# The second layer norm of an attention and mixture-of-experts block: normalised on ScalarE in one step, scaled and shifted while it leaves PSUM, and finished aside for the scatter

**Profiler page.** How to read it: one execution, slowest core, us unless ns; L and a number is a source line. 1 busy time by engine, 2 the same in 40 slices (tenths; PEclk the granted TensorE clock), 3 DMA queues, 4 the chain that set the end, 5 groups by cost and what they waited for, 6 DMA issues and landing times.

```text
span 332.5 us, 5977 instructions
## 1 busy us (share of the span) xinstructions
PE 269.7 (81%) x1665; PEld 208.8 (63%) x1666; DVE 232.9 (70%) x900; ACT 165.1 (50%) x518; POOL 204.8 (62%) x255
## 2 busy tenths in 40 slices
PE   3896988898989888888967999999999999883000
PEld 3274456574857466655735899889999888772000
DVE  0466659898889968997798755645454777663990
ACT  4043282367435572278223456565565766653540
POOL 6703214856786586838756765556656687774981
PEclk9998999999999999999996999999999999999555
DMA  7929300115626346932156974556558788869692
GB/s 258 345 65 365 101 2 17 66 49 174 198 73 191 98 142 208 298 84 81 64 155 197 267 205 154 157 162 185 166 168 235 223 275 257 257 208 346 233 360 105
DMA packets 41436, 59.78 MB, mean 180 GB/s; under 512 B 5092, under 2 KB 29880, under 8 KB 41404
## 3 DMA queue, kind: packets, MB, share of 16 engines
q1 hardware_dynamic: 34312, 39.91, 41.2%
q0 software_dynamic: 6528, 17.90, 15.2%
q10 hardware_dynamic: 564, 1.59, 1.4%
HBM read 33.57 MB, written 25.80 MB: 179 GB/s over the span
## 4 chain that ended last, share of the span: by engine, by line
PE 40%; DVE 34%; DMA 10%; issue 5%; ACT 3%; POOL 3%; SPq 1%; POOLq 0%; DVEq 0%; ACTq 0%
PE bank L1253 12%; PE bank L914 6%; PE bank L1263 6%; DMA p_win<-slots 5%; PE bank L1110 3%; DVE h_sb L1396 3%; DVE bank L1776 3%; DVE st L1370 3%; DMA ys<-pt_win,row_i 2%; PE bank L1051 2%; DMA ht<-in_L_attn_x_dram 2%; PE bank L957 2%; PE bank L1076 2%; PE bank L1130 2%; DVE xs L1418 2%
## 5 line engine op out<-in xcount | busy, mean ns | idle before, releaser
L609 POOL DMA_INDIRECT slots<-h_sb,slot_i x64 | 63.4, 991 | 31.6 <-DVE slot_i L1467 16.3
L1253 PE MATMUL bank<-ht,v_wide 128*128 128x128 f32 x576 | 77.1, 277 | 0.4 <-DVE xs L1418 0.4
L1253 PEld LDWEIGHTS bank<-ht,v_wide 128*128 128x128 f32 x576 | 71.0, 194 | 0.7 <-DVE xs L1418 0.6
L664 POOL DMA_INDIRECT ys<-pt_win,row_i x40 | 38.8, 971 | 23.6 <-ACT pt_win L692 18.9
L1765 DVE TENSOR_TENSOR act_t<-bank,sg 128x128 f32<-128x128 f32 x72 | 20.8, 289 | 37.9 <-ACT sg L861 37.6
L692 ACT ACTIVATE ht<-bank 128x256 f32<-128x256 f32 x104 | 39.7, 381 | 14.6 <-PE bank L914 14.0
L1263 PE MATMUL bank<-w_dn,act_t 128*128 x144 | 43.4, 383 | 0.9 <-DVE act_t L1765 0.8
L664 POOL DMA_INDIRECT ys<-y_more,row_i x32 | 31.1, 972 | 17.7 <-ACT y_more L692 16.1
L1110 PE MATMUL bank<-w_route,ht 128*128 128x272 f32 x128 | 37.5, 417 | 5.0 <-ACT ht L692 2.5
L914 PE MATMUL bank<-ident,p_win 128*128 128x128 f32 x198 | 36.4, 279 | 3.7 <-DMA p_win<-slots 2.2
L914 PEld LDWEIGHTS bank<-ident,p_win 128*128 128x128 f32 x198 | 26.0, 143 | 19.4 <-issue 6.3
(11 more groups left out here) (263 smaller groups left out, 516.3 us busy)
## 6 DMA issues: line engine op xcount, KB each, us to landing
p_win<-slots SPq DMA_DIRECT2D x67, 129.0 KB, 2.3
slots<-pads SPq DMA_DIRECT2D x28, 129.0 KB, 4.8
xs<-in_L_attn_x_dram SPq DMA_DIRECT2D x3, 1024.0 KB
wmod_sb<-ys SPq DMA_DIRECT2D x12, 256.0 KB, 4.5
w_gu<-ys SPq DMA_DIRECT2D x10, 256.0 KB, 2.8
mod_bc<-mod_rows_out SPq DMA_DIRECT2D x4, 512.0 KB, 5.3
w_dn<-in_L_ffn_w_down_dram SPq DMA_DIRECT2D x1, 2048.0 KB, 9.6
h_sb<-ys SPq DMA_DIRECT2D x8, 256.0 KB, 3.6
```

Source lines behind the costliest of these rows:

```text
L609: pool.indirect_dma_start(out=slots, out_offset=bass.IndirectOffsetOnAxis(ap=slot_i[:, k, j:j + 1], axis=0), in_=h_sb[:, j, :], in_offset= ...
L664: pool.indirect_dma_start(out=ys, out_offset=bass.IndirectOffsetOnAxis(ap=row_i[:, col:col + 1], axis=0), in_=y_sb[y], in_offset=None).the ...
L1253: last = mm(bank[2 + k % 2][:, half * P:(half + 1) * P], w_now[:, k, c, half * M:(half + 1) * M], ht[:, k, c, :], start=(c == 0), stop=(c ...
```

**Timings so far.**

| what | value |
|---|---|
| median of 3 runs | 331.27 us (330.88 to 332.88) |
| the profiled execution, its own time | 334.39 us |
| its span in the profile | 332.5 us, 5977 instructions |
| PE busy | 269.7 us (81%) |
| DVE (VectorE) busy | 232.9 us (70%) |
| ACT (ScalarE) busy | 165.1 us (50%) |
| POOL (GpSimd) busy | 204.8 us (62%) |
| chain that ended last, by engine | PE 40%, DVE 34%, DMA 10%, issue 5%, ACT 3%, POOL 3% |

**Task.**

```python
sa, ca, ga, sb, cb, gb = (mod[:, 0], mod[:, 1], mod[:, 2], mod[:, 3], mod[:, 4], mod[:, 5])
ga = (2 * (ga >= 0) - 1) * jnp.maximum(jnp.abs(ga), 0.25)
gb = (2 * (gb >= 0) - 1) * jnp.maximum(jnp.abs(gb), 0.25)
h = _layernorm(x, axis=-1) * (1 + ca) + sa
x = x + ga * _L0_attn_ref(h, L0_attn_Wq, L0_attn_Wk, L0_attn_Wv, L0_attn_Wo)
h = _layernorm(x, axis=-1) * (1 + cb) + sb
x = x + gb * _L0_ffn_ref(h, L0_ffn_gate_w, L0_ffn_w_gate, L0_ffn_w_up, L0_ffn_w_down, L0_ffn_ws_gate, L0_ffn_ws_up, L0_ffn_ws_down)
```

**Modification.** ScalarE normalises a tile in one step: it multiplies with the inverse deviation and adds a shift, the negative product of mean and inverse deviation, that VectorE works out for a group of tiles (`normalise`, `shifts_of`). TensorE transposes this unscaled `x_hat`. Scale and shift are columns of one number for each partition now, from eight small products at the start, and ScalarE applies them while it moves the transposed tile from PSUM to SBUF, in two instructions for a tile instead of one. The rows for the scatter are made aside: GpSimd multiplies `x_hat` with 1 + cb for all eight tiles, and adds sb for the first four tiles of a batch; VectorE adds it for the last four. VectorE normalises the last tile of a batch in one step. The modulation of the attention's last tile (`at_modulate`) moves from VectorE to ScalarE for the batches behind the first. GpSimd's instructions stand in a new order, with the scatters in pairs of tiles.

```diff
@@ -122,7 +122,7 @@
         wmod_flat = wmod_sb[:].rearrange("p c n -> p (c n)")
         kt_bd = wmod_flat[:, 0:H * P].rearrange("p (c i n) -> p c i n", c=C, i=CH)
-        mod_col = sb("mod_col", [P, 2 * C * B])
+        mod_col = sb("mod_col", [P, 4 * C * B])
         GA, SB_, CB, GB = range(4)
...
@@ -137,8 +137,17 @@
...
-        def scale_no(b, j):
+        def hat_no(b, j):
             return b * (TPB - 1) + j
+
+        def hat(j):
+            return x_hat[:, j, :] if j < TPB - 1 else x_hat_last
+
+        def row_no(b, j):
+            return b * TPB + j
+
+        shifts = ["00", "10", "30"] + [f"{n}{b}" for b in range(1, B) for n in (0, 1)]
+        BY_POOL = GROUP
...
@@ -195,10 +204,11 @@
         mv = sb("mv", [P, TPB, 2])
         veps = sb("veps", [P, TPB])
         rstd = sb("rstd", [P, TPB])
-        less_mean = sb("less_mean", [P, TPB])
-        scaled = sb("scaled", [P, TPB - 1, D])
+        shift = sb("shift", [P, TPB])
+        x_hat = sb("x_hat", [P, TPB - 1, D])
         centred = sb("centred", [P, 2, D])
         sm_hrep = centred[:].rearrange("p a d -> p (a d)")
+        x_hat_last = centred[:, 0, :]
         sg = sb("sg", [P, UNROLL, M])
         act_sb = sb("act_sb", [P, UNROLL, M])
...
@@ -611,50 +621,58 @@
                         in_=h_sb[:, j, :], in_offset=None).then_inc(scattered[j // 2], 16)
             def scale(b, j):
-                pool.wait_ge(S["x_centred"], scale_no(b, j) + 1)
-                pool.tensor_tensor(scaled[:, j, :], scaled[:, j, :], mbc(b, CB), ALU.mult).then_inc(S["x_scaled"], 1)
+
+                row = h_sb[:, j, 0:D]
+                if j < TPB - 1:
+                    pool.wait_ge(S["x_hat"], hat_no(b, j) + 1)
+                else:
+                    pool.wait_ge(S["x_hat_last"], b + 1)
+                if b > 0:
+                    pool.wait_ge(scattered[j // 2], b * (2 * 16 * TOPK))
+                pool.tensor_tensor(row, hat(j), mbc(b, CB), ALU.mult).then_inc(S["h_scaled"], 1)
+                if j < BY_POOL:
+                    pool.wait_ge(S["h_scaled"], row_no(b, j) + 1)
+                    pool.tensor_tensor(row, row, mbc(b, SB_), ALU.add).then_inc(S["h_rows"], 1)
+
+            def scatter_pair(b, j):
+                if j < BY_POOL:
+                    pool.wait_ge(S["h_rows"], b * BY_POOL + j + 2)
+                scatter(j)
+                scatter(j + 1)
             rsqrt(0, 0)
-            pool.wait_ge(S["ld_ws"], 48)
-            pool.wait_ge(S["mod_first"], 16)
-            scale(0, 0)
-            scale(0, 1)
             for b in range(B):
                 rsqrt(b, 1)
-                scale(b, 2)
-                scale(b, 3)
+                if b == 0:
+                    pool.wait_ge(S["ld_ws"], 48)
+                    pool.wait_ge(S["mod_first"], 16)
+                if b == 1:
+                    pool.wait_ge(S["mod_in"], 16 * (B - 1))
+                scale(b, 0)
+                scale(b, 1)
                 if b > 0:
                     pool.wait_ge(S["slots_ready"], b * GPB)
-                    scatter(GROUP)
-                scale(b, 4)
-                if b > 0:
-                    scatter(GROUP + 1)
-
+                    scatter_pair(b - 1, GROUP)
                     pool.wait_ge(S["y_ps"], b * TPB)
                 pool.tensor_tensor(wsd_gated[:], wsd_sb[:], mbc(b, GB), ALU.mult).then_inc(S["wsd_ready"], 1)
+                scale(b, 2)
                 if b > 0:
-                    scatter(GROUP + 2)
-                scale(b, 5)
-                if b > 0:
-                    scatter(GROUP + 3)
+                    scatter_pair(b - 1, GROUP + 2)
+                scale(b, 3)
                 if b + 1 < B:
                     last_norm(b + 1)
                 if b == 0:
                     rsqrt(b, 3)
-                scale(b, 6)
+                scale(b, 4)
+                scale(b, 5)
                 pool.wait_ge(S["slots_ready"], b * GPB + 1)
-                scatter(0)
-                scatter(1)
+                scatter_pair(b, 0)
                 if b + 1 < B:
                     rsqrt(b + 1, 0)
                 rsqrt(b, 2)
-                if b + 1 < B:
-                    if b == 0:
-                        pool.wait_ge(S["mod_in"], 16 * (B - 1))
-                    scale(b + 1, 0)
-                    scale(b + 1, 1)
-                scatter(2)
-                scatter(3)
+                scale(b, 6)
+                scatter_pair(b, 2)
+                scale(b, 7)
             for part in range(HALVES - 1, PARTS):
                 pool.wait_ge(S["slots_ready"], part + 1)
                 for i in range(PART):
@@ -723,7 +741,18 @@
             def h_copy(b, j):
                 act.wait_ge(S["tr_ps"], b * TPB + j + 1)
-                copy(ht[:, j % UNROLL, :, :].rearrange("p c n -> p (c n)"), bank[0][:, 0:D]).then_inc(S["tr_sb"], 1)
+                for c in range(C):
+                    last = act.activation(ht[:, j % UNROLL, c, :], bank[0][:, c * P:(c + 1) * P], ACT.Identity,
+                                          scale=mod_col[:, ds((3 * C + c) * B + b, 1)],
+                                          bias=mod_col[:, ds((2 * C + c) * B + b, 1)])
+                last.then_inc(S["tr_sb"], 1)
+
+            def at_modulate(b):
+                act.wait_ge(S["at_xnt"], b + 1)
+                for k in range(C):
+                    act.activation(at_ht[:, k, :], bank[7][:, k * P:(k + 1) * P], ACT.Identity,
+                                   scale=mod_col[:, ds((C + k) * B + b, 1)],
+                                   bias=mod_col[:, ds(k * B + b, 1)]).then_inc(S["at_h"], 1)
             def at_exp(b, g):
                 act.wait_ge(S["at_sub"], b * (HG + 1) + g + 1)
@@ -744,12 +773,12 @@
                 else:
                     copy(pt_sink[:], bank[PT_BANK[g]][0:H * SINKS, 0:P]).then_inc(S["at_pts"], 1)
-            def centre(b, j):
-                act.wait_ge(S["ln_veps"], norm_no(b, norm_of(b, j)))
+            def normalise(b, j):
+                act.wait_ge(S["shift_ready"], shifts.index(f"{norm_of(b, j)}{b}") + 1)
                 if b > 0:
-                    act.wait_ge(S["h_ready"], (b - 1) * TPB + j + 1)
-                act.activation(scaled[:, j, :], xcols(b * TPB + j), ACT.Identity, bias=less_mean[:, j:j + 1])\
-                    .then_inc(S["x_centred"], 1)
+                    act.wait_ge(S["h_scaled"], row_no(b - 1, j) + 1)
+                act.activation(x_hat[:, j, :], xcols(b * TPB + j), ACT.Identity, scale=rstd[:, j:j + 1],
+                               bias=shift[:, j:j + 1]).then_inc(S["x_hat"], 1)
...
@@ -774,12 +803,13 @@
             second_keys(0, range(CH))
             own_values(0)
             act.wait_ge(ld_x[0], 16)
-            centre(0, 0)
-            centre(0, 1)
+            normalise(0, 0)
             act.wait_ge(S["setup_ps"], SMALL_GATE)
             copy(sm_ga[:], bank[1][0:NB, 0:D]).then_inc(S["sm_gate_sb"], 1)
             act.wait_ge(S["sm_sub"], 1)
             act.activation(sm_p[:], sm_p[:], ACT.Exp, scale=SCALE).then_inc(S["sm_exp"], 1)
+            act.wait_ge(S["cols_ready"], 2)
+            act.wait_ge(S["mod_out"], 16)
             for b in range(B):
                 if b > 0:
...
@@ -792,14 +822,14 @@
                 else:
                     second_keys(b, range(3, CH))
                     own_values(b)
-                centre(b, 2)
-                centre(b, 3)
+                normalise(b, 1)
                 tanh(b, 1)
                 if b > 0:
                     act_copy(b, 1)
                 h_copy(b, 1)
+                normalise(b, 2)
                 at_exp(b, 0)
-                centre(b, 4)
+                normalise(b, 3)
                 tanh(b, 2)
                 at_probs(b, 0)
...
@@ -808,29 +838,27 @@
                     small_out_t()
                 at_exp(b, 1)
                 at_exp(b, 2)
-                centre(b, 5)
+                normalise(b, 4)
                 tanh(b, 3)
                 at_probs(b, 1)
                 act_copy(b, 3)
                 h_copy(b, 3)
                 at_exp(b, 3)
...
-                if b > 0:
-                    centre(b, 6)
+                normalise(b, 5)
...
                 h_copy(b, 4)
-                if b == 0:
-                    centre(b, 6)
+                if b > 0:
+                    normalise(b, 6)
                 tanh(b, 5)
                 act.wait_ge(S["at_ot"], b + 1)
                 copy(o_t[:].rearrange("p c n -> p (c n)"), bank[6][:, 0:D]).then_inc(S["at_ots"], 1)
-                if b + 1 < B:
-                    centre(b + 1, 0)
-                    centre(b + 1, 1)
+                if b == 0:
+                    normalise(b, 6)
                 act_copy(b, 5)
...
@@ -839,6 +867,9 @@
                 tanh(b, 7)
                 act_copy(b, 7)
                 h_copy(b, 7)
+                if b + 1 < B:
+                    at_modulate(b + 1)
+                    normalise(b + 1, 0)
             tanh(B, 0)
             act_copy(B, 0)
```

(98 more changed lines are left out.)

**Forecast.** No single engine was taken to set the pace in the batches, with VectorE full around batch changes. 331.3 - 5.5 + 3 + 0.5 + 1 = 330.3 us, lowered to 329.8 us for fewer collisions; 323.5 to 336 us in 8 of 10 cases.

**Effect.** Change in run time: +2.6%.

| what | before | after |
|---|---|---|
| median | 332.59 us (330.62 to 333.87, 10 runs) | 341.34 us (337.86 to 344.39, 10 runs) |
| ratio after / before | | 1.026, 95% interval 1.022 to 1.0301 |
| profiled execution, its own time | 334.39 us | 338.1 us |
| its span | 332.5 us | 336.3 us |

What follows compares the result with a forecast made beforehand.

Steps and rivals of the forecast that it cites:

- VectorE's saving against the price of GpSimd's passes: Batches: VectorE loses 9.7 us plus some 2 us of passes, about half counts, 5.5 us saved; GpSimd's added 16 us charged 1 us.
- 3 us for the eviction: Tile eviction by ScalarE in two instructions: 5.8 us extra over 32 tiles, about half counted, 3 us added.
- fewer collisions with waits: VectorE collides less often with dependent waits, which lowers the forecast from 330.3 to 329.8 us.
- The late queue of GpSimd: Batch changes: GpSimd 1.5 to 2 us late per batch, inverse deviations hold up VectorE, gain lost, time near 335 us.
- the size of the eviction: ScalarE's tile eviction: two pieces at 0.284 us take 0.57 us against 0.388 us, 0.18 us more per tile, 5.8 us in all.
- The share of it that counts: PE's weight load waits for the eviction copy 18 times, so about half of the 5.8 us counts, 3 us.
- The start: Eight small products at the start cost about 0.5 us net, as the first tile no longer waits for `h_sb`.

**Why the prediction was wrong.**

It forecast 329.8 us, with a range of 323.5 to 336 us; 341.34 us was measured, against 332.59 us before in the same comparison.

**The cause.** The change took work from VectorE and gave ScalarE and GpSimd more of it, and both stand on the way of the batches. First, the transposed tile leaves PSUM in two instructions of 0.462 us each, 0.81 us a tile where one copy took 0.388 us, and PE idles 11.2 us for it where it idled 1.7 us. Second, beside GpSimd's passes, 20 of them added and the others in a new order, VectorE's own instructions take longer, so that its busy time fell only from 232.9 to 227.4 us. Either alone holds the kernel above its old time: with one plain copy put back it took 337.6 us, 1.26% above the kernel before; with GpSimd's passes shrunk to one column in three of four batches 338.06 us, 1.66% above it; with both together 326.69 us, 2.16% below it. With the plain copy and without GpSimd's 16 additions it took 335.68 us, which is the old time within the noise (ratio 1.0035, 0.9986 to 1.0085), and without the additions alone 341.63 us, as slow as the changed kernel. So the eviction costs 1.3% beside the whole passes and 3.8% without them, the passes 0.9% beside the two-piece eviction and 3.4% without it. The small passes also shrink 21 multiplications that the kernel before had, so the figures for the passes are for all of them, and what the change's own share of them costs wasn't measured apart. The two costs hide behind each other, and which of them is the larger can't be told: the times give the eviction more, by less than the intervals can tell, and the lengths of batches 1 and 2 give the passes more (6.7 us against 4.4 us, each put back first).

**The step that failed most: VectorE's saving against the price of GpSimd's passes.** The prediction took 5.5 us off the time, about half of some 11.7 us of work that VectorE loses, and charged GpSimd 1 us. Without its 3 us for the eviction its sum is 327.3 us, 1.2% under the time before. With the plain copy put back the kernel was 1.26% above the time before, 2.5% or some 8 us away from that. VectorE's work did go: with the plain copy and the small passes its busy time is 14.7 us under that of before, 218.2 us, and batches 1 and 2 take 67.2 us and not 72.1 us. That kernel also lacks GpSimd's old multiplications in three batches, so it bounds the saving from above. With whole passes VectorE's busy time is only 5.5 us under that of before: GpSimd's passes stretch what VectorE still does. Its choice of experts shows it, 9.8 us before and 14.7 us after for six rounds of seven small instructions, as does `hot`, 581 ns in the changed kernel and 293 ns with the small passes. This stretch wasn't in the prediction's sum, which took another 0.5 us off for fewer collisions with waits, though the kernel before showed it: `h_sb` of 128x256 took 0.48 us at 68.18 us, and 0.89 us at 72.31 us beside a multiplication of GpSimd.

The page "SBUF — State Buffer" of the Trainium skill, section "Who interferes with whom", says that a VectorE instruction with two inputs in SBUF contends with a GpSimd instruction that reads SBUF, and that the first to start holds the other off. The trace agrees for `hot`, which reads two tiles of SBUF: with the plain copy put back a GpSimd addition ran from 111.05 to 111.78 us, and `hot`, which started at 111.11 us, ended at 111.93 us. `place`, which reads PSUM, stayed at 0.22 us.

**The late queue of GpSimd cost time in one kernel at most.** The prediction's way to the other side was that late square roots hold up VectorE at every batch change, with 335 us as the bad case. The trace after shows no wait of another engine for a result of GpSimd between 40 and 178 us. With the plain copy put back VectorE idled 3.0 us in six waits for the square roots, and 0.2 us with the additions left out as well. The stretch stayed there without the additions (VectorE's busy time 228.7 us, the seven instructions 15.8 us), so the multiplications alone bring it. The kernel before had nearly as many whole multiplications, 28 against 32, and its seven instructions took 9.8 us, so the new order of GpSimd's work is a likely reason; no run put the old order back, and this stays open. So does how much of the small passes' gain is queue and how much is stretch, as they relieve both.

**The second step that failed: the size of the eviction.** The prediction took 0.284 us for a piece, a row of five in 1.42 us divided by five, from instructions that have a scale for each partition but no bias, and added two of them to 0.57 us. Two rows of after in the groups by form show such pieces with a scale alone and the plain copy of a piece of the same size:

```profile
L786 ACT ACTIVATE wmod_sb<-bank,own_rows 128x128 f32<-128x128 f32 x24 | 6.9, 390 | 0.0
...
L710 ACT ACTIVATE act_t<-bank 128x128 f32<-128x128 f32 x29 | 8.0, 277 | 5.7 <-PE bank L945 5.7
```

277 ns plain, 390 ns with a scale, 462 ns with scale and bias. A row of five hides how long the last piece takes: the one that waits has to wait for its whole duration, 0.462 us here, and the pair took 0.81 us. The extra per tile is 0.42 us and not 0.18 us, 13.5 us for 32 tiles and not 5.8 us. The page "ScalarE: Activation LUTs" of the Trainium skill, in its section "What ACT_TABLE_LOAD costs", has the rule: each operand of one value for each partition adds about 93 ns to an instruction. The trace agrees: two operands added 462 - 277 = 185 ns.

**The share of it that counts, and luck.** The prediction let half of the extra count, 3 us. By the ratios above the pair costs some 4.5 us in the changed kernel, a third of the 13.5 us, though PE's idle time for the tile rose by 9.5 us; put into the kernel before, it cost 1.08% or some 3.6 us, and PE's idle time rose to 8.1 us. So the 3 us came out near these by two errors that offset each other, a size too small and a share too large. With the small passes the pair costs 3.8%, some 12.8 us, nearly all of it: the share depends on what else holds the batches up.

**The start.** The prediction put 0.5 us net on the eight small products; in the chain after they take 1.88 us, and the first gate and up product starts at 31.16 us against 30.48 us, 0.7 us later. That term held.

**What to carry to other kernels.**

Work that is taken from the busiest engine is a gain only as far as the engines that get it have slack inside the same ring of waits; a busy share of 50% or 62% over the span doesn't show that. Price as well what the moved work does to the engine that was to be relieved: VectorE's busy time fell by 5.5 us beside whole passes of GpSimd and by 14.7 us beside small ones. Price an instruction that others wait for by its whole duration from a row with the same operands, and not by its part of a row of them. When one suspect is taken away and only half of the loss comes back, take away the second one alone and both together: here either alone gave back 0.9% or 1.3%, and both gave 4.8%. Take away only what the change added, or say what else went: the small passes also shrank work that the kernel before had.

**What the runs showed that was not expected.**

Tiny VectorE instructions can be held up by more than their own length: a copy of 128x8 took 0.16 us in the trace before and 0.61 us beside a GpSimd addition of 128x256 that took 0.66 us. With the additions taken out and the plain copy put back the same seven instructions still added up to 15.8 us, mostly on other ones of the seven. One that was met by a multiplication is `counted_b` at 107.25 us, which took 0.62 us and ended at 107.87 us, beside a multiplication that ended at 107.85 us.
